# A norm split over ScalarE, GpSimd and VectorE in the last half step of a Mamba layer, with the transposes one slot earlier

**Profile.** How to read it: one execution, slowest core, us unless ns; L and a number is a source line. 1 busy time by engine, 2 the same in 40 slices (tenths; PEclk the granted TensorE clock), 3 DMA queues, 4 the chain that set the end, 5 groups by cost and what they waited for, 6 DMA issues and landing times. The chain is left out here.

```text
span 1937.4 us, 33856 instructions
## 1 busy us (share of the span) xinstructions
PE 1840.6 (95%) x11560; PEld 1419.7 (73%) x11560; DVE 1455.9 (75%) x1751; ACT 988.6 (51%) x2216; POOL 1208.3 (62%) x947
## 2 busy tenths in 40 slices
PE   6599999999999999999999999999999999788996
PEld 5477777777777777777777777777777777566885
DVE  6877787777776776777677777777777777795778
ACT  5365555555555545555555455555555555432431
POOL 3485757667666667666757667666667766743533
PEclk9799999999999999999999999999999999988998
DMA  3322222122212222222222222212222223101211
GB/s 107 116 93 72 86 77 82 70 81 75 78 56 86 77 80 73 77 86 66 82 77 86 66 82 65 93 50 87 77 85 67 77 80 114 51 22 55 79 35 44
DMA packets 55546, 145.80 MB, mean 75 GB/s; under 512 B 11841, under 2 KB 17089, under 8 KB 51266
## 3 DMA queue, kind: packets, MB, share of 16 engines
q1 hardware_dynamic: 55362, 143.46, 22.4%
HBM read 138.03 MB, written 5.25 MB: 74 GB/s over the span
## 5 line engine op out<-in xcount | busy, mean ns | idle before, releaser
L711 DVE SCALAR_TENSOR_TENSOR xch<-psum,cw,xch 128x1023 f32<-128x1023 f32 x180 | 229.8, 1277 | 185.9 <-ACT xch L535 185.9
L557 ACT ACTIVATE abc<-abc,tabs 128x128 f32<-128x128 f32 x1024 | 312.7, 388 | 46.5 <-POOL abc L429 46.5
L964 PE MATMUL psum<-xt_h,unit_wh 128*128 128x512 f32 x656 | 259.8, 396 | 17.4 <-DVE bc L711 10.0
L964 PE MATMUL psum<-xt_h,unit_wl 128*128 128x512 f32 x656 | 258.5, 394 | 0.0
L964 PE MATMUL psum<-xt_l,unit_wh 128*128 128x512 f32 x656 | 258.4, 394 | 0.0
L479 POOL TENSOR_TENSOR xdec<-xtok,tabs 128x512 f32<-128x512 f32 x112 | 130.6, 1166 | 181.9 <-ACT xtok L562 181.9
L483 POOL TENSOR_TENSOR xdt<-xtok,tabs 128x512 f32<-128x512 f32 x128 | 183.8, 1436 | 82.6 <-ACT xtok L562 82.6
L895 DVE TENSOR_TENSOR abc<-abc,gb 128x1024 f32<-128x1024 f32 x128 | 182.6, 1426 | 41.7 <-ACT gb L565 20.4
L964 PE MATMUL psum<-out_wh,zt_h 128*128 128x512 f32 x512 | 213.5, 417 | 0.0
L964 PE MATMUL psum<-gate_wh,xt_h 128*128 128x512 f32 x512 | 212.6, 415 | 0.7 <-ACT gb L565 0.7
L1109 PEld LDWEIGHTS psum<-xdt,abc 128*64 128x64 f32 x4096 | 130.5, 138 | 100.3 <-issue 86.4
(11 more groups left out here) (172 smaller groups left out, 4135.8 us busy)
## 6 DMA issues: line engine op xcount, KB each, us to landing
abc<-acs_scratch SPq DMA_DIRECT2D x128, 512.0 KB, 3.8
unit_raw<-w_unit SPq DMA_DIRECT2D x79, 256.0 KB, 2.6
raw<-w_out SPq DMA_DIRECT2D x16, 1026.0 KB, 6.6
raw<-w_gate SPq DMA_DIRECT2D x16, 1024.0 KB, 4.9
f_raw<-w_unit SPq DMA_DIRECT2D x20, 256.0 KB, 2.6
down_raw<-w_down SPq DMA_DIRECT2D x11, 256.0 KB, 2.8
acc<-x SPq DMA_DIRECT2D x2, 1024.0 KB, 6.7
tables_scratch<-xch SPq DMA_DIRECT2D x1, 2048.0 KB, 10.3
```

Source lines behind the costliest of these rows:

```text
L557: last = act.activation(abc[c % 2][:, h, :], abc[c % 2][:, h, :], ACT.Exp, bias=tabs[half][:, 0, c, h:h + 1])
L711: dve.scalar_tensor_tensor(dst[:, j:TOK], prod[:, 0:TOK - j], w[:, 3 - j:4 - j], dst[:, j:TOK], ALU.mult, ALU.add).then_inc(sem["tap"], 1)
L964: mm = pe.matmul(dst, a, b, start=(i == 0), stop=(i == n - 1))
```

**Starting point.**

- time, median of 3 runs: 1936.72 us (1936.59 to 1938.45)
- profiled execution, its own time / its span: 1939.17 / 1937.4 us
- busy share of the span: PE 95%, DVE 75%, POOL 62%, ACT 51%
- stretch 1700 to 1710 us, busy: PE 8.55, DVE 9.72, ACT 4.19, POOL 6.49 us
- stretch 1741.6 to 1749.6 us, busy and granted clock: PE 7.99, DVE 0.69 us; clock 0.68
- stretch 1749.6 to 1761.6 us, busy and granted clock: PE 6.16, DVE 10.14 us; clock 0.80
- exponential of the decays (ACT, 1024 in all): 388 ns each, 8 in a slot
- in slot 4 (DVE): both scalings, the addition: 1.27, 1.26, 1.41 us
- start of a 512-column matmul after the one before: 0.43 us at 1741.6 us, 0.23 us at 1747 us

**Task.**

```python
x = x + _layernorm(mamba(_layernorm(x)))        # in_proj, conv, silu, chunked scan,
                                                # rms norm, gate, out_proj
x = x + _layernorm(ffn(_layernorm(x)))          # silu(gate) * up, truncated to int8,
                                                # down, truncated to int8
...
def _layernorm(x, axis=-1, eps=1e-05):
    m = jnp.mean(x, axis=axis, keepdims=True)
    v = jnp.var(x, axis=axis, keepdims=True)
    return (x - m) / jnp.sqrt(v + eps)
```

**Modification.** For chunks 0 to 5 the scaling of the first norm (`mix`) goes from VectorE to ScalarE, as scale times value plus a shift, and the residual addition (`add_input`) to GpSimd; for all chunks the scaling of the second norm goes to ScalarE, which writes the buffer that TensorE transposes. GpSimd makes the shifts (minus mean times reciprocal deviation) and does so, with the two powers, ahead of the mask of the next chunk instead of behind it. The transposes and the split stand one slot earlier. In the tail the transpose of the last z stands ahead of the wait for the addition before it; the half units are reordered, and both get a third quarter of the tokens, so that the feed-forward's first tile has only the last 256. Left out of the diff are the declarations of the two semaphores and of `shift`.

```diff
 AHEAD = 4
+SPREAD = NCH - 2
 ROUND = float(2 ** 23)
...
 
-            def finish_pool(c):
-                for k, ready, done, src, dst in ((c - 2, "fin_veps", "fin_rstd", veps, rstd), (c - 3, "fin_veps1", "fin_rstd1", veps2, rstd2)):
-                    if 0 <= k < NCH:
-                        pool.wait_ge(sem[ready], k + 1)
-                        pool.tensor_tensor(dst[:, k:k + 1], src[:, k:k + 1], mhalf[:, k:k + 1], ALU.pow).then_inc(sem[done], 1)
+            def first_scale(k):
+                pool.wait_ge(sem["fin_veps"], k + 1)
+                pool.tensor_tensor(rstd[:, k:k + 1], veps[:, k:k + 1], mhalf[:, k:k + 1], ALU.pow).then_inc(sem["fin_rstd"], 1)
+                if k < SPREAD:
+                    pool.wait_ge(sem["fin_rstd"], k + 1)
+                    pool.tensor_scalar(shift[:, 0, k:k + 1], mv[:, k, 0:1], rstd[:, k:k + 1], -1.0, ALU.mult, ALU.mult
+                                       ).then_inc(sem["fin_shift"], 1)
+
+            def second_scale(k):
+                pool.wait_ge(sem["fin_veps1"], k + 1)
+                pool.tensor_tensor(rstd2[:, k:k + 1], veps2[:, k:k + 1], mhalf[:, k:k + 1], ALU.pow).then_inc(sem["fin_rstd1"], 1)
+                pool.wait_ge(sem["fin_rstd1"], k + 1)
+                pool.tensor_scalar(shift[:, 1, k:k + 1], mv2[:, k, 0:1], rstd2[:, k:k + 1], -1.0, ALU.mult, ALU.mult
+                                   ).then_inc(sem["fin_shift1"], 1)
+
+            def add_input(k):
+                pool.wait_ge(sem["fin_mix"], k + 1)
+                if k == 0:
+                    pool.wait_ge(sem["fin_x"], 16)
+                pool.tensor_tensor(x1[:, k, :], x1[:, k, :], acc[:, k, :], ALU.add).then_inc(sem["fin_x1"], 1)
 
...
                         more = not (last and half)
+                        if last and half == 1:
+                            if c >= 2:
+                                first_scale(c - 2)
+                            if c >= 3:
+                                second_scale(c - 3)
                         if c < NCH - 1 or more:
...
                             unit_low(u, u % 2, None)
-                        if last and half == 1:
-                            finish_pool(c)
+                        if last and half == 1 and c >= 2:
+                            add_input(c - 2)
                         if start:
...
             groups(pool, group)
-            for c in range(NCH, NCH + 3):
-                finish_pool(c)
+            second_scale(SPREAD - 1)
+            first_scale(NCH - 2)
+            first_scale(NCH - 1)
+            second_scale(NCH - 2)
+            second_scale(NCH - 1)
             pool.wait_ge(sem["waited"], SLOTS + HSTEPS)
...
 
-            def finish_act(c):
-                k = c - 4
-                if 0 <= k < NCH:
-                    act.wait_ge(sem["fin_xnt"], k + 1)
-                    act.activation(xt_h[:, :, k * CHUNK:(k + 1) * CHUNK],
-                                   p_fin(k).rearrange("p (k n) -> p k n", k=KT), ACT.Copy).then_inc(sem["fin_xth"], 1)
+            def input_high(k):
+                act.wait_ge(sem["fin_xnt"], k + 1)
+                act.activation(xt_h[:, :, k * CHUNK:(k + 1) * CHUNK],
+                               p_fin(k).rearrange("p (k n) -> p k n", k=KT), ACT.Copy).then_inc(sem["fin_xth"], 1)
+
+            def mix(k):
+                act.wait_ge(sem["fin_shift"], k + 1)
+                act.activation(acc[:, k, :], acc[:, k, :], ACT.Identity, bias=shift[:, 0, k:k + 1], scale=rstd[:, k:k + 1]
+                               ).then_inc(sem["fin_mix"], 1)
+
+            def second_norm(k):
+                act.wait_ge(sem["fin_shift1"], k + 1)
+                if k >= 2:
+                    act.wait_ge(sem["fin_xnt"], k - 1)
+                act.activation(bc_next[:, k % 2, 0:DIM], x1[:, k, :], ACT.Identity, bias=shift[:, 1, k:k + 1],
+                               scale=rstd2[:, k:k + 1]).then_inc(sem["fin_xn"], 1)
 
...
                             out_high(hs)
-                        if last and half == 1:
-                            finish_act(c)
+                        if last and half == 1 and c >= 2:
+                            mix(c - 2)
+                        if last and half == 1 and c >= 3:
+                            second_norm(c - 3)
+                            input_high(c - 3)
                         if c < NCH - 1 or more:
...
             groups(act, group)
-            square(SLOTS - 1)
             act.wait_ge(sem["outp"], SLOTS - 1)
             z_high(SLOTS - 1)
-            for c in range(NCH, NCH + 4):
-                finish_act(c)
+            square(SLOTS - 1)
+            for k in range(SPREAD - 1, NCH):
+                second_norm(k)
+                input_high(k)
 
...
 
-            def second_norm(k):
-                dve.wait_ge(sem["fin_rstd1"], k + 1)
-                if k >= 2:
-                    dve.wait_ge(sem["fin_xnt"], k - 1)
-                dve.tensor_scalar(bc_next[:, k % 2, 0:DIM], x1[:, k, :], mv2[:, k, 0:1], rstd2[:, k:k + 1],
-                                  ALU.subtract, ALU.mult).then_inc(sem["fin_xn"], 1)
-
             def residual(k):
...
                 dve.wait_ge(sem["fin_mix"], k + 1)
-                if k == 0:
-                    dve.wait_ge(sem["fin_x"], 16)
                 dve.tensor_tensor(x1[:, k, :], x1[:, k, :], acc[:, k, :], ALU.add).then_inc(sem["fin_x1"], 1)
+
+            def second_stats(k):
                 dve.wait_ge(sem["fin_x1"], k + 1)
...
                 dve.tensor_tensor(veps[:, k:k + 1], mv[:, k, 1:2], ss[:, k:k + 1], ALU.add).then_inc(sem["fin_veps"], 1)
-
-            def finish_dve(*steps):
-                for step, k in steps:
-                    if 0 <= k < NCH:
-                        step(k)
 
...
                             silu(conv_no(no), dst)
-                        if last and half == 1:
-                            finish_dve((second_norm, c - 3), (residual, c - 2))
                         if not start:
                             add_out(n - 1, (c - 1) % NCH, first and n <= NCH)
-                        if last and half == 1:
-                            finish_dve((first_stats, c - 1), (input_low, c - 4))
+                        if last and half == 1 and c < NCH - 1:
+                            if c >= 1:
+                                first_stats(c - 1)
+                            if c >= 2:
+                                second_stats(c - 2)
+                            if c >= 3:
+                                input_low(c - 3)
             groups(dve, group)
-            dve.wait_ge(sem["outp"], SLOTS - 1)
             z_low(SLOTS - 1)
+            first_stats(NCH - 2)
+            second_stats(SPREAD - 1)
+            input_low(NCH - 4)
             add_out(SLOTS - 1, NCH - 1, False)
-            for c in range(NCH, NCH + 4):
-                finish_dve((first_stats, c - 1), (residual, c - 2), (second_norm, c - 3), (input_low, c - 4))
+            first_stats(NCH - 1)
+            residual(NCH - 2)
+            second_stats(NCH - 2)
+            input_low(SPREAD - 1)
+            residual(NCH - 1)
+            second_stats(NCH - 1)
+            input_low(NCH - 2)
+            input_low(NCH - 1)
             dve.wait_ge(sem["ysq"], SLOTS)
...
 
-            def half_ffn_unit(u):
+            def ffn_unit_part(u, tokens):
                 no = LAST_UNIT + 1 + u
...
                 pe.wait_ge(sem["gate_silu"], SLOTS)
-                product(psum[:, 2 * u, :], [((unit_wh[no % 2][:, k, :], unit_wl[no % 2][:, k, :]),
-                                             (xt_h[:, k, 0:512], xt_l[:, k, 0:512])) for k in range(KT)])
+                pe.wait_ge(sem["fin_xtl"], tokens.stop // CHUNK)
+                bank = psum[:, 2 * u:2 * u + 2, :].rearrange("p b n -> p (b n)")
+                product(bank[:, tokens], [((unit_wh[no % 2][:, k, :], unit_wl[no % 2][:, k, :]),
+                                           (xt_h[:, k, tokens], xt_l[:, k, tokens])) for k in range(KT)])
 
...
 
-            def finish_pe(c):
-                k = c - 4
-                if 0 <= k < NCH:
-                    pe.wait_ge(sem["fin_xn"], k + 1)
-                    if k >= NCH // 2:
-                        pe.wait_ge(sem["y"], SLOTS)
-                    if k >= 2:
-                        pe.wait_ge(sem["fin_xtl"], k - 1)
-                    for i in range(KT):
-                        mm = pe.transpose(p_fin(k)[:, i * 128:(i + 1) * 128], bc_next[:, k % 2, i * 128:(i + 1) * 128], ident[:, :])
-                    mm.then_inc(sem["fin_xnt"], 1)
+            def input_transpose(k):
+                pe.wait_ge(sem["fin_xn"], k + 1)
+                if k == NCH // 2:
+                    pe.wait_ge(sem["yoff_e"], 7 * HSTEPS)
+                if k > NCH // 2:
+                    pe.wait_ge(sem["y"], SLOTS)
+                if k >= 2:
+                    pe.wait_ge(sem["fin_xtl"], k - 1)
+                for i in range(KT):
```

(29 more changed lines are left out.)

**Estimate beforehand.** A loop within the slot, from ScalarE's token copy to the next (15.2 us), was taken to bound the last half step's slots, no longer VectorE. Sum: +8.7 + 1.0 - 4.0 - 1.0 = +4.7, so 1941.4 us, range 1933.0 to 1947.0.

**Effect.** The kernel needs nearly the same time, 0.45% more.

The changed kernel takes 1945.84 us (median of 6 runs, 1942.85 to 1946.69) against 1936.65 us of the kernel before (6 runs, 1934.92 to 1938.45): ratio 1.0045, 95% interval 1.0032 to 1.0058, so 9.2 us slower. The profiled execution took 1946.28 us, its span is 1944.5 us.

A forecast was written before the change was run, and what follows sets the result against it.

The forecast's parts named there:

- VectorE no longer bounds the slots: Last half step: two scalings and an addition, 1.27 + 1.26 + 1.41 us in slot 4, leave VectorE, which stops bounding.
- The slots, forecast 8.7 us longer for slots 3 to 6: Last half step: four slots of 15.2 us take 60.8 us, 8.7 more than the 52.1 before.
- one loop, from token copy to token copy: Within each slot of the last half step: ScalarE's token copy to the next one takes 15.2 us, handovers 0.5 included.
- Three prices: Per slot, between token copies: eight exponentials on ScalarE 3.1 us, GpSimd's pows 2.0 and its mask 1.5.
- The shifts, a bare estimate of 1.4: GpSimd, per slot: two shift operations ahead of the mask take 1.4 us together, estimated without a measured row.
- The way that the prediction named to come out not slower: GpSimd: pows and shifts at 0.5 us each shorten four slots by 1.4, slot 2 by 0.7, giving 1935.1 us.
- Slot 2, forecast 1.0 us longer: Slot 2 of the last half step: one pow, one shift and one scaling add about 1.0 us.
- The tail, forecast 4.0 us shorter: From the last z to the last transposed low part: 4.0 us less than the 24.9 before.
- 2.8, 2.4 and 1.2: Tail: z's transpose 2.8 us earlier, first half unit 2.4 less at 0.23 a matmul, quarter units give back about 1.2.
- The feed-forward's start, forecast 1.0 us shorter: Feed-forward start: shorter gate, but the tanh still waits for the copy of w_down, so 1.0 us less.

**Why the prediction was right in direction and range, and what it had wrong inside.**

The forecast was 1941.4 us, slower by 4.7, with a range of 1933 to 1947; measured were 1945.84 against 1936.65 us, slower by 9.2 (6.2 to 11.2 by the interval of the ratio). Direction and range held; the size was about half.

**The main cause.** The change puts the two scalings of the norm on ScalarE, in line behind the eight exponentials of the next chunk, and hangs everything else on them: GpSimd's residual addition, and behind it the decay of the state, waits for the first scaling, and TensorE's transposes, and behind them the output product, wait for the second. So two loops of nearly the same length run once through every slot:

- through the state, read start to start in one slot: pows and shifts 2.75, mask 1.12, exponentials 2.35, scaling 0.88, residual addition 1.22, decay of the state 1.15, state and y 1.32, z 1.36, output addition and statistics 1.89 us, and then the pows again: 14.04 us;
- through TensorE: transposes and output product; from there to the exponentials either through VectorE's addition and statistics, the pows and the mask, or through the gate and its tanh; then both scalings and the transposes again. The way through the statistics set slots of 14.8 to 16.1 us in a second profile of the changed kernel, with the output product wholly or half at the lower clock. At the full clock this loop would have about 13.2 us. That is an estimate: in a round of 15.7 us, with the first loop cut, transposes and output product took 5.8 us, and they took 3.3 us in the first profile of the changed kernel at the full clock.

Cutting only the first (decay of the state ahead of the addition) gave 1944.2 us, cutting only the second (transposes a slot later) 1943.9 us, cutting both 1931.4 us, against 1945.8 us of the changed kernel: 14.4 us for both, under 2 for either, which the intervals do not tell from nothing. With only the second cut the slots kept 13.7 to 14.1 us, the length of the first loop, at granted clocks of 0.88 and of 1.00. With only the first cut they had 14.8 to 15.6 us in the run profiled, much of the output product at the lower clock; at the full clock that cut was not seen. Moving GpSimd's mask ahead of the pows, which takes it off the first loop and off the way through the statistics but leaves the way through the gate, gave 1940.5 us and slots of 13.5, in part at the lower clock (granted 0.88). Before the change VectorE was busy 97 to 98% of these slots, and they averaged 13.0 us; with both loops cut they take 11.4 to 11.8. So the work that left VectorE was worth something, and the loops took it and more.

**VectorE no longer bounds the slots.** The prediction said so, and it was right: VectorE was busy 9.6 of 14.04 us, and waited 4.2 us in each slot for the decay of the state.

**The slots, forecast 8.7 us longer for slots 3 to 6.** They took 4.3 us more in one profile and 8.9 in another (61.05 against 52.12). Here a step failed, and that the size came near is luck. The prediction closed one loop, from token copy to token copy through mask, exponentials, both scalings, transposes and two copies, and priced it at 15.2 us. That loop exists, but has 13.1 us: in slots of 14.04 us GpSimd idles 0.91 on it for VectorE's statistics, which are not part of it. Three prices were too high. Eight exponentials took 2.45 us, not eight times 0.388, since the next one starts before the last has ended; the pows took 0.55 us each in most slots, where 1.0 was taken; and the mask 1.1, where 1.5 was. The shifts, a bare estimate of 1.4, took 0.26 and 1.13 us. What was missed are the two loops above, which bind before it. The way that the prediction named to come out not slower was pows and shifts at 0.5 us each, 2.0 in a slot; they took 2.5, near to that, and the slots were longer all the same, because the loop priced in this way did not set them.

**Slot 2, forecast 1.0 us longer.** It took 3.1 more (12.8 against 9.7): the residual addition and the decay of the state stand on GpSimd behind ScalarE's scaling, and the next chunk's multiply behind them, 1.9 us after its token copy was there. The way from slot 7 to the last z, for which the forecast had no term, took 0.9 to 1.2 us more (10.8 before).

**The tail, forecast 4.0 us shorter.** From the last z to the last low part it took 4.8 less (24.9 to 20.2), the same in a second profile, and by the terms that were named. The first half unit of the feed-forward starts 1.3 us behind the last z instead of 5.2 and takes 2.8 us instead of 5.2, at the full clock; of these 6.2 us together about 1.5 are lost further on, where the quarter units stand ahead of the last transposes. The forecast had 2.8, 2.4 and 1.2. Done alone on the kernel before, the new order of the tail made it 4.4 us longer instead (29.3): the half unit then waits for the fourth low part and starts no sooner than before, and the quarter units, 5.2 us at the lower clock, delay the last transposes. So the gain needs that low part to be made by slot 7. It does not need the transposes a slot earlier in all slots: with them put back, and two of them in slot 7, the tail still took 20.6 us.

**The feed-forward's start, forecast 1.0 us shorter.** The tanh came sooner as said, and the second tile started 1.6 us earlier behind the last low part. From the last low part to the end both kernels take 176.0 us all the same: after TensorE's idle 3.7 us eight matmuls of the second tile started 0.43 us apart instead of 0.23, and eight times 0.2 us are the 1.6 us.

**What stays open.** The 3.2 us by which the first profile of the changed kernel is later ahead of the last half step are not the change's: the same instructions took 1652.4 to 1660.0 us in eight profiles, and 1657.1 in the second profile of the changed kernel. From slot 1 to the end the two profiles are 3.9 and 8.3 us longer than the kernel before. Why the lower clock came in one execution of the changed kernel and not in another was not settled, nor in how many executions the loop through TensorE sets the slots and not the one through the state.

**What to carry to other kernels.**

Before work is moved off a busy engine, follow each of its results once round the slot, through every engine's own order, until it meets itself: a wait on such a loop comes back in every slot, while the busy shares (here 49% on ScalarE) show room. Look for all such loops and for the second longest, because cutting one alone showed under 2 us of 14.4. A consumer of a freshly moved result belongs a slot later, and behind whatever the next slot needs first.

**What the runs showed of the hardware.**

TensorE idled 3.1 to 3.3 us ahead of the transposes of slots 4 to 6 in both profiles of the changed kernel. In the first the output product then ran with matmuls 0.23 us apart (2.4 GHz; granted clock 1.00 over the slot), in the second with 0.43 us for six to twelve of its twelve matmuls (1.2 GHz; 0.82 to 0.85), so that the same kernel had slots of 14.0 us or of 14.8 to 16.1. The Trainium skill ("TensorE: Matmul & The Clock Gate", part 1) says of the number of matmuls that run before the clock has risen that "it's run-variable"; the six and twelve of the second profile agree. Why the clock did not fall in the first, no run here shows.

VectorE's product of y and gate took 1.43 us in slots 4 to 6 of the first profile of the changed kernel, where it ran beside GpSimd's multiplies, and 0.69 us with the decay of the state first, where it ran ahead of them. In the second profile it took 0.83 to 0.90 us beside a multiply, and the multiply that began during it 1.49 instead of 1.04. The Trainium skill ("GPSIMD Engine Reference", section 1, Specifications) lists GpSimd's SBUF interfaces as shared with VectorE, with contention where a VectorE instruction has two SBUF inputs; these durations agree. In the first profile this lay on the loop through the state, 0.7 us in each slot.
